# The last tile of every fourth packed round is fetched by SyncE, row by row, in a graph-network kernel

**Trace summary.** One profiled execution on the slowest core, in us unless ns is written; L12 is line 12 of the kernel. 1 busy time (PEld: TensorE's weight loads), 2 busy tenths in 40 slices (PEclk: granted clock), 3 DMA queues, 4 the chain that ended last, 5 costly groups with the idle time before them and its releaser, 6 DMA issues.

```text
span 2019.1 us, 36322 instructions
## 1 busy us (share of the span) xinstructions
PE 1477.7 (73%) x8103; PEld 1129.9 (56%) x8104; DVE 1107.0 (55%) x3739; ACT 606.0 (30%) x1576; POOL 1510.5 (75%) x1597
## 2 busy tenths in 40 slices
PE   2776667877877777777777777777777777777776
PEld 1655655655655555555555555555555565555565
DVE  7886465455555555545555555555555555555545
ACT  3323423232323323232323232322232323223222
POOL 7777777777777777777777777777777777777774
PEclk9866787778788888888888878887878878878778
DMA  5222222222222222222222222222222222222221
GB/s 123 57 63 61 61 63 61 63 61 65 60 64 61 64 60 65 60 64 61 64 60 65 60 64 61 64 64 61 64 61 64 60 65 60 64 61 64 60 65 39
DMA packets 96794, 127.32 MB, mean 63 GB/s; under 512 B 31070, under 2 KB 70941, under 8 KB 96768
## 3 DMA queue, kind: packets, MB, share of 16 engines
q0 software_dynamic: 50720, 103.98, 19.8%
q1 hardware_dynamic: 45850, 23.03, 4.2%
q10 hardware_dynamic: 198, 0.00, 0.0%
HBM read 120.48 MB, written 6.40 MB: 63 GB/s over the span
## 4 chain that ended last, share of the span: by engine, by line
PE 29%; POOL 24%; issue 18%; DVE 12%; DMA 6%; ACT 5%; DVEq 5%; ACTq 0%; POOLq 0%; SPq 0%
POOL rows L574 24%; PE agg L1375 11%; PE msg L1396 9%; DMA rows<-in_x_dram,idx 6%; DVEq L991 4%; PE gates L1433 3%; PE gates L1428 2%; PE turn L1419 2%; ACT sums_room L635 2%; DVE work L1011 1%; DVE messages_T L1000 1%; DVE root_a L1048 1%; PE gates L1427 1%; PE gates L1429 1%; DVE rstd L1050 1%
## 5 line engine op out<-in xcount | busy, mean ns | idle before, releaser
L574 POOL DMA_INDIRECT rows<-in_x_dram,idx x1398 | 1324.6, 947 | 426.0 <-issue 391.6
L1375 PE MATMUL agg<-onehot,rows 128*128 128x128 f32 x3136 | 602.9, 344 | 102.6 <-DMA rows<-in_x_dram,idx 73.9
L1396 PE MATMUL msg<-sums_room,w_type 128*128 128x320 f32 (+1 forms) x1568 | 491.3, 473 | 168.4 <-issue 165.1
L1375 PEld LDWEIGHTS agg<-onehot,rows 128*128 128x128 f32 x3136 | 495.9, 237 | 173.6 <-issue 162.7
L1396 PEld LDWEIGHTS msg<-sums_room,w_type 128*128 128x128 f32 x1568 | 326.1, 216 | 366.4 <-issue 280.0
L635 ACT ACTIVATE sums_room<-agg 128x512 f32<-128x512 f32 x295 | 176.1, 597 | 541.0 <-PE agg L1375 540.7
L984 DVE TENSOR_TENSOR onehot<-code_T,codes 128x640 f32<-128x640 f32 (+1 forms) x295 | 243.0, 862 | 62.9 <-PE agg L1375 62.2
L1419 PE MATMUL turn<-loops,spread 16*128 16x128 bf16 x700 | 83.7, 251 | 203.8 <-ACT loops L635 203.8
L1023 DVE TENSOR_TENSOR sums_room<-turn,x_turned 128x512 f32<-128x512 f32 x175 | 121.0, 691 | 202.4 <-PE turn L1419 201.7
L635 ACT ACTIVATE counts<-cnt 128x192 f32<-128x192 f32 x99 | 32.8, 331 | 593.9 <-PE cnt L1358 586.6
L574 POOL DMA_INDIRECT rows<-in_x_dram,src_T x170 | 167.9, 988 | 53.9 <-issue 51.2
(11 more groups left out here) (169 smaller groups left out, 1254.0 us busy)
## 6 DMA issues: line engine op xcount, KB each, us to landing
rows<-in_x_dram,idx POOLq DMA_INDIRECT x1398, 2.5
x_next<-in_x_dram SPq DMA_DIRECT2D x97, 64.0 KB
x_tile<-in_x_dram SPq DMA_DIRECT2D x97, 64.0 KB
out_dram<-out_tile SPq DMA_DIRECT2D x97, 64.0 KB
rows<-in_x_dram,src_T POOLq DMA_INDIRECT x170, 2.6
work<-in_dst_dram SPq DMA_DIRECT2D x1, 607.5 KB
work<-in_src_dram SPq DMA_DIRECT2D x1, 607.5 KB
work<-in_edge_type_dram SPq DMA_DIRECT2D x1, 607.5 KB
```

What stands on the lines that cost most here:

```text
L574: nc.gpsimd.indirect_dma_start(out=to, out_offset=None, in_=x[:, :], in_offset=bass.IndirectOffsetOnAxis(ap=index, axis=0),).then_inc(done ...
L1375: last = nc.tensor.matmul(agg[c][:, ds(offs[c][k] * TYPES, CODES)], (rows_second if second else rows)[:, start + k, :], onehot[c][:, k, :] ...
L1396: nc.tensor.matmul(msg[:, 0:cols], w_type[:, t, :], sums[:, t, 0:cols], start=t == 0, stop=False, skip_group_check=True)
```

**Starting point.**

- median of 3 runs: 2022.9 us
- the profiled execution: 2020.84 us
- its span in the trace: 2019.1 us
- TensorE, matmuls busy: 1477.7 us (73%)
- VectorE busy: 1107.0 us (55%)
- ScalarE busy: 606.0 us (30%)
- GpSimd busy: 1510.5 us (75%)
- mean granted TensorE clock: 0.827 of full speed
- packets of GpSimd's DMA queue, of SyncE's: 50720, 45850

**Computes.**

```python
all_msgs = jnp.einsum('nh,thd->ntd', h, message_W) + message_b
msg = all_msgs[src, edge_type]
messages = jax.ops.segment_sum(msg, dst, num_segments=num_nodes)
gi = messages @ gru_w_ih.T + gru_b_ih
gh = h @ gru_w_hh.T + gru_b_hh
r = jax.nn.sigmoid(i_r + h_r)
z = jax.nn.sigmoid(i_z + h_z)
n = jnp.tanh(i_n + r * h_n)
# the layer's result, then the residual and a normalisation
x = _layernorm(x + (1.0 - z) * n + z * h, axis=-1)
```

**Change tried.** The packed rounds from round 16 on are taken in spells of four (21 of them). The last tile of the first round of each spell is left out of GpSimd's list. SyncE loads that tile's column of 128 row numbers into `fetch_idx`; in each of the four rounds of the spell before, it reads 32 of them into registers, 16 at a time, and issues one copy of 512 bytes for each, from `x` to `rows_fetched` (32 partitions x 4 rows). After the fourth round it waits for all 128, waits for the slot in `rows` and issues one copy from `rows_fetched` to it. TensorE waits for the hand-over beside the slot's gathers. The 17 semaphores of the second round's gathers become 3.

```diff
+    SPELL_SHIFT = 2
+    SPELL = 1 << SPELL_SHIFT
+    FIRST_SPELL = EARLY + 1
+    SPELLS = (LAST - FIRST_SPELL - 1) // SPELL
+    BATCH = P // SPELL
...
+        fetch_idx = sb("fetch_idx", [1, P], I32)
+        rows_fetched = sb("rows_fetched", [BATCH, SPELL, HID])
...
+            def load_fetch_idx(r):
+                with nc.allow_non_contiguous_dma(reason="one column of indices, once in SPELL rounds"):
+                    sp.dma_start(fetch_idx[0:1, :], src_T[:, ds(column(r, ROUND - 1), 1)]).then_inc(fetch_idx_in, 16)
+
+            def fetch_rows(spell, i):
+                sp.wait_ge(fits_ready, 1)
+                sp.wait_ge(fetch_idx_in, spell * 16 + 16)
+                for a in range(0, BATCH, 16):
+                    _, nodes = nc.values_load_multi_w_load_instructions(
+                        fetch_idx[0:1, ds(i + SPELL * a, 16, SPELL)], engines=[sp.engine], min_val=0, max_val=NODES - 1,
+                        skip_runtime_bounds_check_because="a src of an edge")
+                    for k, node in enumerate(nodes):
+                        sp.dma_start(rows_fetched[a + k:a + k + 1, ds(i, 1), :],
+                                     x[ds(node, 1), :]).then_inc(fetched[k % 4], 16)
+
+            def hand_over_rows(spell, r):
+                r, landed = sp.snap(r), sp.snap(spell * (4 * P) + 4 * P)
+                for q in range(4):
+                    sp.wait_ge(fetched[q], landed)
+                sp.wait_ge(tiles_done[2], r)
+                sp.dma_start(rows[:, ROUND - 1, :],
+                             rows_fetched[:, :, :]).then_inc(handed, 16)
...
-                with sp.Fori(EARLY + 1, last) as r:
+                sp.wait_ge(fields_copied, CHUNKS)
+                load_fetch_idx(FIRST_SPELL + SPELL)
+                with sp.Fori(0, SPELLS - 1) as spell:
+                    with sp.Fori(0, SPELL) as i:
+                        round_(sp.snap(spell * SPELL + i + FIRST_SPELL))
+                        fetch_rows(spell, i)
+                    hand_over_rows(spell, spell * SPELL + (FIRST_SPELL + SPELL))
+                    sp.wait_ge(handed, spell * 16 + 16)
+                    load_fetch_idx(spell * SPELL + (FIRST_SPELL + 2 * SPELL))
+                with sp.Fori(0, SPELL) as i:
+                    round_(i + (FIRST_SPELL + (SPELLS - 1) * SPELL))
+                    fetch_rows(SPELLS - 1, i)
+                hand_over_rows(SPELLS - 1, FIRST_SPELL + SPELLS * SPELL)
+                for r in range(FIRST_SPELL + SPELLS * SPELL, last):
                     round_(r)
...
-            def gather_packed(due, count=3):
+            def gather_packed(due, count=3, left_out=0):
                 for c in range(count):
-                    n, start = GROUPS[c], START[c]
+                    n, start = GROUPS[c] - (left_out if c == 2 else 0), START[c]
...
-                with pool.Fori(2, ROUNDS - EARLY) as due:
-                    gather_packed(due)
+                gather_packed(2)
+                due = pool.alloc_register("due")
+                pool.reg_mov(due, 2)
+                with pool.Fori(0, SPELLS):
+                    for i in range(SPELL):
+                        pool.reg_add(due, due, 1)
+                        gather_packed(pool.snap(due), left_out=int(i == SPELL - 1))
+                for r in range(FIRST_SPELL + SPELLS * SPELL + 1, LAST):
+                    gather_packed(r - (EARLY - 1))
...
+                    elif start + k == ROUND - 1 and since(r, FIRST_SPELL + SPELL):
+                        by_sync = (r - FIRST_SPELL) >> SPELL_SHIFT
+                        pe.wait_ge(handed, by_sync * 16)
+                        pe.wait_ge(gathered[start + k], (((SPELL - 1) * r + FIRST_SPELL + SPELL - 1) >> SPELL_SHIFT) * 16)
                     else:
                         pe.wait_ge(gathered[start + k], r * 16)
...
-                each_round(pe, round_)
+                for r in range(FIRST_SPELL + SPELL):
+                    round_(r)
+                with pe.Fori(FIRST_SPELL + SPELL, LAST) as r:
+                    round_(r)
                 last_round()
```

More of the change, by code:

```diff
@@ L291, in gnn_kernel @@
         gathered = [sem(f"gathered{k}") for k in range(EARLY_ROUND)]
-        gathered_second = [sem(f"gathered_second{k}") for k in range(EARLY_ROUND)]
+        gathered_second = [sem(f"gathered_second{c}") for c in range(3)]
+        fetch_idx_in = sem("fetch_idx_in")
+        handed = sem("handed")
+        fetched = [sem(f"fetched{q}") for q in range(4)]
         idx_ready = [sem(f"idx_ready{c}") for c in range(3)]
@@ L585, in gather_early @@
                     gather((rows_second if r == 1 else rows)[:, k, :], src_T[:, column:column + 1],
-                           (gathered_second if r == 1 else gathered)[k])
-            def gather_packed(due, count=3):
+                           gathered_second[c] if r == 1 else gathered[k])
+            def gather_packed(due, count=3, left_out=0):
                 for c in range(count):
-                    n, start = GROUPS[c], START[c]
+                    n, start = GROUPS[c] - (left_out if c == 2 else 0), START[c]
                     pool.wait_ge(fits_ready, 1)
@@ L1260, in _ @@
                     nc.vector.memset(g_raw[:, BLOCKS - 1, :], value).then_inc(g_pad, 1)
-                for k in range(TYPES):
-                    dve.wait_ge(gathered_second[k], 16)
+                for c, n in enumerate(EARLY_GROUPS):
+                    dve.wait_ge(gathered_second[c], n * 16)
                 nc.vector.memset(b_wide[:, :], 0.0).then_inc(g_bias_zero, 1)
@@ L1369, in sum_tiles @@
                     if second:
-                        pe.wait_ge(gathered_second[start + k], 16)
+                        pe.wait_ge(gathered_second[c], n * 16)
                     elif not since(r, 1):
                         pe.wait_ge(gathered[start + k], 16)
+                    elif start + k == ROUND - 1 and since(r, FIRST_SPELL + SPELL):
+                        by_sync = (r - FIRST_SPELL) >> SPELL_SHIFT
+                        pe.wait_ge(handed, by_sync * 16)
+                        pe.wait_ge(gathered[start + k], (((SPELL - 1) * r + FIRST_SPELL + SPELL - 1) >> SPELL_SHIFT) * 16)
                     else:
```

**Outcome.** New time over old: 1.5888, so slower.

| | before | after |
|---|---|---|
| median of 8 runs each | 2023.14 us | 3213.81 us (3212.49 to 3216.91) |
| ratio, 95% interval | | 1.5888 [1.587, 1.5905] |
| the profiled execution, its span | 2020.84, 2019.1 us | 3214.17, 3212.3 us |
| TensorE, GpSimd busy | 73%, 75% | 51%, 46% |
| mean granted TensorE clock | 0.827 | 0.691 |

A forecast was written before the change was run, and what follows sets the result against it. Two nearly tied rings, GpSimd's gathers (about 20.0 us a round) and TensorE, VectorE and ScalarE, bound the packed rounds. Taking 12 us off for moved gathers, with SyncE's added work a tie, gave 2011 us, between 1996 and 2100.

The forecast's parts named there:

- A tie on SyncE: SyncE's fetching in the packed rounds: 81 us of work a spell against a spell of 80 us.
- The copy of a row: SyncE's issue of one fetched row: estimated at 0.41 us, so 13 us for the 32 of a round.
- The two loads of 16 row numbers: SyncE reading row numbers into registers each round: 1.3 to 2.7 us for 16 values, 4 us for two loads.
- The three old transfers: Transfers SyncE already issued each round before the change: put at 1.7 us a round.
- the hand-over and the next column: SyncE's work once a spell, passing on fetched rows and loading the next row numbers: some 5 us.
- The strongest way to the other side: SyncE becomes the slowest ring: 92 us a spell adds about 250 us, milder 84 us gives 2105 us; slower 0.40.
- The gain of moving the gathers, 12 us: One gather in 64 leaves GpSimd in packed rounds: 26 us at the most, 12 us taken off.
- The small transfers in the queues: SyncE's row copies as load on the DMA queues: the prediction gave this no price.

**Why the prediction was wrong.**

The main cause of the 1191 us is that SyncE became the slowest ring, the repeating chain of work that sets the time of a round: its instructions for a round take 33.2 us, and the other engines need 20. With half of the 32 row copies and one of the two loads left out the kernel took 1995.2 us, with only 4 copies 1996.4 us, and with the same 32 transfers but fixed source rows and no loads 2408.7 us, where SyncE's round was 23.55 us. What matters is how long SyncE is occupied, not what the DMA queues carry.

- *A tie on SyncE, 81 us of work in a spell of four rounds, which last 80.* This is the step that failed. SyncE's work in a spell measured 138.1 us. The copy of a row was put at 0.41 us and takes 0.75: 32 x 4 x 0.34 us = 43.5 us of the miss. The two loads of 16 row numbers were put at 4 us a round and take 6.5 (3.27 us each): 10 us. The three old transfers with the loop around them take 2.6 us instead of 1.7: 3.6 us. The 5 us for the hand-over and the next column were right (5.3 us).
- *Why the row was mis-sized.* The estimate mixed the 0.25 us of small copies with fixed addresses and the spacing of round transfers whose address in HBM comes from a register. The target of a row copy is a slot in SBUF picked by a loop variable, and no copy that the estimate was taken from had such a target. Copies of one row, added to the kernel before in SyncE's idle time, took 0.25 us to issue with both addresses fixed, 0.23 us with the source from a register, and 0.53 us as soon as the target came from one. The other 0.22 us of the 0.75 are address arithmetic and gaps.
- *Why the load was mis-sized.* TensorE's queue took 1.23 us for five or six values and SyncE 0.48 us for one. The prediction took 1.3 to 2.7 us for 16, as if most of it were paid once; 3.27 us for 16 is 0.20 us a value. The Trainium skill, Runtime: NRT & Kernel Launch, section Instruction fetch mechanics, puts a TENSOR_LOAD that fills registers from HBM at about 200 ns a register, even for many at once; here the values lie in SBUF, and this trace shows the same price for 16 of them.
- *The strongest way to the other side.* The prediction did name the mechanism, SyncE as the slowest ring, as its rival with a chance of 0.40 for slower. It priced it at some 250 us, with 0.50 us a row and 92 us a spell; it was 1191 us, with 0.75 us a row and 138.1 us a spell. The range ended at 2100 us, although this rival, at either of its own prices (2105 us, and 250 us more than before), lay above it.
- *The gain of moving the gathers, 12 us.* This was too low. With SyncE's round kept under 20 us, 21 gathers fewer on GpSimd gave 26.7 us, and with spells of eight rounds 10 fewer gave 12.2 us: all of the 1.25 us each, within the spread of the runs. The prediction scaled it by the share of the chain that ran through gathers, 32%. But the chain is one path through two rings, GpSimd's gathers and the loop through TensorE, VectorE and ScalarE, that are nearly tied. The better sign was GpSimd's own row: 34 us of waiting for indices in 1750 us, and the same 34 us after the gathers were taken out. By this it set the pace in nearly all of the stretch.
- *The small transfers in the queues* were given no price, and none was seen: the kernel took the same time with 4 and with 16 copies a round. With all 32 kept and only SyncE's work for them made shorter, two thirds of the 1191 us went, and SyncE's work alone accounts for the 1191 us to within 3%. The Trainium skill, DMA: Bandwidth & Descriptors, section Rules for kernel authors, says that spreading DMAs over SyncE, ScalarE and GpSimd does not help bandwidth and only saves the sequencer's issue time; here the sequencer's time decided the outcome, 0.535 us of it for the issue of each row, and it was spent, not saved. GpSimd gave up 1.25 us for a gather of 128 rows, and SyncE paid 128 x 0.75 + 8 x 3.27 = 122 us for the same rows.

Left open: the whole kernel with fixed targets for the row copies, by unrolling the four rounds, was not run. At 0.50 us a row they would make a round of 16 + 6.5 + 2.6 = 25 us on SyncE, an estimate from the priced copies and the loads, still over 20 us.

**What to carry to other kernels.**

Before work moves to an idle engine, multiply its count by the price of the whole step in that engine's stream (issue, address arithmetic, register loads) and compare it with the period of the loop; below the period it cost nothing here, above it every microsecond was paid in every round. Take the price from an operation with the same kinds of addresses, and where the trace has none, measure a handful in idle time first. If an engine in a loop waits for almost nothing but its own issue, as GpSimd did here (34 us in 1750), its work removed can count in full, whatever its share of one chain, until another ring takes over.

**What the runs showed of the hardware that was not expected.**

- On SyncE the issue of a copy of one row took 0.25 us with fixed addresses, 0.23 us with a source in HBM from a register, and 0.53 us with a target in SBUF from a register; 2 KB into one partition cost the same as 512 bytes, 16 rows into 16 partitions 0.42 us.
- A load of 16 values from SBUF into SyncE's registers took 3.27 us, where a single one took 0.48 us.
- TensorE's granted clock was lower in the kernel in which it had less to do. The windows (us, then busy time and count of TensorE, of its weight loads, VectorE, ScalarE and GpSimd, then clock, DMA share and GB/s), before, then after:

```profile
300.00:1900.00 1600.00, 1203.19 (x6541) 907.87 (x6540) 837.14 (x2877) 471.55 (x1280) 1210.33 (x1280) 0.83 0.23 62
```

```profile
300.00:1900.00 1600.00, 809.90 (x3876) 632.75 (x3873) 487.79 (x1688) 277.83 (x755) 706.37 (x748) 0.67 0.16 38
```

The clock fell while TensorE waited 10.44 us for `x_next`: in the stretch of work before the wait it was 1.00 of full speed (2.4 GHz), and in the 16.3 us after it 0.50 (1.2 GHz). Windows with the same columns, before and after that wait:

```profile
1523.00:1544.30 21.30, 16.57 (x100) 12.49 (x100) 10.32 (x36) 5.94 (x17) 12.62 (x14) 1.00 0.17 41
...
1554.70:1571.00 16.30, 11.33 (x58) 9.94 (x59) 8.38 (x33) 3.77 (x11) 6.59 (x7) 0.50 0.12 29
```

Timeline of TensorE, start, us, in the two rounds:

```profile
1527.83 0.55 PE L1417 MATMUL cnt<-node_mask,type_mask 128*128 128x16 bf16 x16
1528.23 1.58 PE L1439 MATMUL agg<-onehot,rows 128*128 128x128 f32 x12
...
1554.73 0.48 PE L1469 MATMUL cnt<-ident,x_next 128*128 128x128 f32 x1 [10.44 <-DMA x_next<-in_x_dram]
1555.00 2.00 PE L1417 MATMUL cnt<-node_mask,type_mask 128*128 128x16 bf16 x16
1557.07 2.93 PE L1439 MATMUL agg<-onehot,rows 128*128 128x128 f32 x12
```

Twelve matmuls of the sums took 1.58 us at the full clock and 2.93 us at half of it, about what the clock accounts for. The 16 count matmuls went from 0.55 to 2.00 us, which is more than the clock explains; the rest is left open. Over the whole kernel a matmul of the sums rose from 344 to 397 ns on average. This made TensorE slower within its rounds; that it cost the kernel nothing follows from SyncE setting the pace and was not tested by itself.
